# A sixth output turn by seven products, and x handed over turned and normalised by rows

### What is the reference?

```python
h   = rmsnorm(layernorm(x)) * ln_weight
q   = h @ w_q.T;  k = ctx @ w_k.T;  v = ctx @ w_v.T          # 32 heads of 128
p   = softmax(where(mask, q @ k.T + position_bias, -inf))     # masked rows give 0
x   = x + tanh(g_xattn) * (layernorm(x) + (p @ v) @ w_out.T)
y   = layernorm(x)
out = x + tanh(g_ffn) * (y @ W_base.T + b_base
                         + top2-weighted sum over 8 experts of (y @ A.T) @ B.T)
```

### What was edited?

Turns 2 to 7 now go by seven (six turns), and two turns of two heads remain behind them instead of four. The weight forms of the extra turn are made between groups 4 and 6, from buffers of their own, and stored from one place. The turns back write the bank into which the next tile's products accumulate, so that there is one add for both. x comes a second time from DRAM, turned by the host's layout; the mean and scale of each token are stored to DRAM as rows, read back broadcast over the partitions, and x is normalised in place by VectorE. The last stage's base weights are loaded into the freed q buffers and split together at head 30, and TensorE's wait for them moves to the first base product.

```diff
-TURNS = (2, 2, 4, 4, 4, 4, 4, 2, 2, 2, 2)
-BY_SEVEN = range(2, 7)
+TURNS = (2, 2, 4, 4, 4, 4, 4, 4, 2, 2)
+BY_SEVEN = range(2, 8)
...
-    made = n - 1 - BY_SEVEN[-1]
-    return [(kind, n - 1, t) for t in range(B) for kind in ("tile", "back")
-            if kind == "tile" or made == 1 + t // HALF]
+    return [("both" if n - 1 == BY_SEVEN[-1] + 1 else "tile", n - 1, t) for t in range(B)]
...
-        for i in range(C + 1):
-            pieces_at[LAST - 1 - C + i] += [("last", i)]
+        pieces_at[LAST - 1] += [("head", LAST), ("last", C)] + [("last", c) for c in range(C)]
+        pieces_at[LAST] = []
...
+            def store_rows():
+
+                sp.wait_ge(ln_chain, 5)
+                for k, src in enumerate((moments[:, :, 0], x_scale[:, :])):
+                    sp.dma_start(row_scr[k, :, :].rearrange("b p -> p b"), src,
+                                 allow_slow_non_contiguous=True).then_inc(rows_stored, 16)
...
+                    if g == V_GROUPS:
+                        sp.wait_ge(rows_stored, 32)
+                        load_row(0, 0)
+                        load_row(1, 0)
+                        load_row(0, 1)
+                        for blk in (B11, B21):
+                            load_xT(blk)
...
-            def normalise(b):
-                n = B + b
-                dve.wait_ge(x_loaded[n % 3], 16 * (n // 3 + 1))
-                dve.tensor_scalar(x_ring[n % 3][:, :], x_ring[n % 3][:, :], moments[:, b, 0:1], x_scale[:, b:b + 1],
-                                  ALU.subtract, ALU.mult).then_inc(x_normed, 1)
+            def normalise(n, blk):
+
+                r, half = blk // 2, blk % 2
+                dve.wait_ge(t_loaded[blk], 16 if blk == B11 else 32)
+                dve.wait_ge(rows_loaded, 48 if half == 0 else 64)
+                for c in range(2):
+                    ins = dve.tensor_tensor(t_raw[blk][:, c, :], t_raw[blk][:, c, :], x_rows[0][half], ALU.subtract)
+                ins.then_inc(x_made, 1)
+                dve.wait_ge(x_made, X_STEPS * n + 1)
+                for c in range(2):
+                    at = 2 * r + c
+                    dve.scalar_tensor_tensor(out=t_raw[blk][:, c, :], in0=t_raw[blk][:, c, :],
+                                             scalar=ln_w_sb[:, at:at + 1], in1=x_rows[1][half],
+                                             op0=ALU.mult, op1=ALU.mult).then_inc(x_made, 1)
...
+                side_lo(g, "A")
+                for n, blk in X_BLOCKS.get(g, ()):
+                    normalise(n, blk)
                 for t in range(PLACES):
                     make_c22(g, t)
...
-            def turn_x(b):
-                n = B + b
-                pe.wait_ge(x_normed, b + 1)
-                pe.wait_ge(c12_made, placed(V_GROUPS + b // 2 - 1, 2 + b % 2))
-                for c in range(C):
-                    ins = pe.transpose(extra[2 + b % 2][:, c * P:(c + 1) * P], x_ring[n % 3][:, c * P:(c + 1) * P],
-                                       ident[:, :])
-                ins.then_inc(x_turned, 1)
...
-                    ins = pe.transpose(bank[:, q * P:(q + 1) * P], acc_seven[:, blk, q % 2, at], ident[:, :])
-                ins.then_inc(out_projected, 1)
+                    pe.matmul(bank[:, q * P:(q + 1) * P], acc_seven[:, blk, q % 2, at], ident[:, :], start=q == 0,
+                              stop=False, is_transpose=True, skip_group_check=True)
...
-                if kind == "tile":
-                    return put_out(n, i, bank, turn)
                 if kind == "unit":
                     return put_unit(n, i, bank, turn)
-                put_back(i, bank)
-                return turn
+                if kind == "both":
+                    put_back(i, bank)
+                return put_out(n, i, bank, turn, start=kind == "tile")
...
+                if t == 0:
+                    pe.wait_ge(piece_lo_made, len(split))
...
-            pe.wait_ge(piece_lo_made, len(split))
```

More of the change, by code:

```diff
@@ L45 @@
 LO_BY_POOL = (S_P1, S_P2, S_P4)
+X_STEPS = 3
+X_BLOCKS = {V_GROUPS: ((0, B11),), V_GROUPS + 1: ((1, B21),), V_GROUPS + 2: ((2, B12), (3, B22))}
 DVE_RING = 6
-TURNS = (2, 2, 4, 4, 4, 4, 4, 2, 2, 2, 2)
-BY_SEVEN = range(2, 7)
+TURNS = (2, 2, 4, 4, 4, 4, 4, 4, 2, 2)
+BY_SEVEN = range(2, 8)
 PAIRS = 2
@@ L70 @@
 W_OUT_PLACES = 4
-W_TURNS = {2: 0, 3: 1, 8: 2, 9: 3, 10: 4}
+W_TURNS = {2: 0, 3: 1, 8: 3, 9: 4, 10: 5}
 W_BEFORE_X = 2
+SIDE = 2
+SIDE_STEPS = (S_P1, S_P2, S_P4, S_P5, S_P7, S_P6, S_P3)
+SIDE_AT = {(4, "C"): S_P1, (4, "B"): S_P2, (5, "A"): S_P4, (5, "C"): S_P5, (5, "B"): S_P7, (6, "A"): S_P6,
+           (6, "C"): S_P3}
 TURN_OF = [n for n, size in enumerate(TURNS) for _ in range(size)]
@@ L114, with in_forms @@
 COUNT = {item: m for m, item in enumerate(WORK)}
+def in_forms(n):
+    return n % 2 == 0 if n < BY_SEVEN[0] else (n - BY_SEVEN[-1]) % 2 == 0
 def done_with(n):
-    return 1 + max(COUNT[item] for item in work_behind(n + 1) if item[0] != "back")
+    return 1 + max(COUNT[item] for item in work_behind(n + 1))
 def form_table():
@@ L162, in placed, with program @@
     return PLACES * g + t + 1
-def program(nc, x, ctx, mask, gates, bias, ln_w, w_v, w_k, w_q, w_o, w_base, b_base, w_ag, w_b, out):
+def program(nc, x, xT, ctx, mask, gates, bias, ln_w, w_v, w_k, w_q, w_o, w_base, b_base, w_ag, w_b, out):
     with ExitStack() as stack:
@@ L175, in program @@
         v_scr = nc.dram_tensor("v_scr", (H // 4, P, B, 4 * P), F32).ap()
+        row_scr = nc.dram_tensor("row_scr", (2, B, P), F32).ap()
         wo_scr = nc.dram_tensor("wo_scr", (len(BY_SEVEN), STEPS, P, 2, BANK), F32).ap()
@@ L221, in program @@
             act_out = [s1(f"act_out{i}", [P, BANK]) for i in range(PLACES)]
+            x_rows = [[x_ring[0][:, :], x_ring[2][:, :]], [x_ring[1][:, :], x_ring[0][:, :]]]
         with ExitStack() as second:
@@ L283, in program @@
             sem(n) for n in ("x_stats_made", "x_moments_made", "ln_chain", "ln_pow"))
-        x_normed, x_turned, x_copied = (sem(n) for n in ("x_normed", "x_turned", "x_copied"))
+        rows_stored, rows_loaded, x_made = (sem(n) for n in ("rows_stored", "rows_loaded", "x_made"))
         wo_loaded, form_summed, form_hi_made, form_lo_made = (
@@ L331, in program, with stores, of_side @@
         wo_out = [t_raw[3], t_sum[0], t_sum[1], t_raw[1]]
+        def stores(k, m):
+            plain = m - (m > SIDE)
+            return plain if k == 3 else 2 * plain + (STEPS if k == 2 and m > SIDE else 0)
         def out_at(m, i):
-            return (3, m) if i == S_P3 else (i % 3, 2 * m + i // 3)
+            if m == SIDE:
+                return 2, stores(2, m) + SIDE_STEPS.index(i)
+            return (3, stores(3, m)) if i == S_P3 else (i % 3, stores(i % 3, m) + i // 3)
+        side_a11, side_a12 = wo_raw[:, 0, :], wo_raw[:, 1, :]
+        side_a21, side_a22 = t_sum[0][:, 0, :], t_sum[0][:, 1, :]
+        side_from = {S_P1: side_a11, S_P2: side_a12, S_P4: side_a22, S_P5: side_a22, S_P7: side_a21, S_P6: side_a22,
+                     S_P3: side_a12}
+        def of_side(i):
+            return STEPS * SIDE + SIDE_STEPS.index(i) + 1
         pieces_at = {h: [("head", h)] for h in STANDARD}
-        for i in range(C + 1):
-            pieces_at[LAST - 1 - C + i] += [("last", i)]
+        pieces_at[LAST - 1] += [("head", LAST), ("last", C)] + [("last", c) for c in range(C)]
+        pieces_at[LAST] = []
         split = [piece for h in STANDARD for piece in pieces_at[h]]
+        first_base = split.index(("last", 0))
         piece_of_head = {h: split.index(("head", h)) for h in STANDARD}
@@ L346, in pieces_of, with raw_place @@
             return [split.index(piece) for piece in pieces_at.get(h, [])]
+        def raw_place(n):
+            kind, i = split[n]
+            if kind == "last" and i < C:
+                return qT[i // 2][:, (i % 2) * D:(i % 2 + 1) * D]
+            return wo_raw[:, n % 2, :]
         def w_base_place(i):
@@ L357, in piece_place @@
                 j = i - FIRST_OF[TURN_OF[i]]
-                if TURN_OF[i] % 2 == 0:
+                if in_forms(TURN_OF[i]):
                     return w_ring[j][:, 0, :].bitcast(F32R), w_ring[j][:, 1, :].bitcast(F32R)
@@ L367, in attn_place @@
             j = h - FIRST_OF[TURN_OF[h]]
-            both = forms if TURN_OF[h] % 2 == 0 else attn_std
+            both = forms if in_forms(TURN_OF[h]) else attn_std
             return both[:, 2 * j, :], both[:, 2 * j + 1, :]
@@ L480, in load_x_tile, with load_row, load_xT @@
                 if n >= 3:
[L481 to L485, removed]
+                    sp.wait_ge(x_stats_made, n - 3 + 1)
+                sp.dma_start(x_ring[n % 3][:, :], x[n, :, :]).then_inc(x_loaded[n % 3], 16)
+            def store_rows():
[3 more added lines that the diff above has]
+                                 allow_slow_non_contiguous=True).then_inc(rows_stored, 16)
+            def load_row(k, half):
+                row = row_scr[k, HALF * half:HALF * (half + 1), :].rearrange("b p -> (b p)")
```

(145 more changed lines are left out.)

### What did one profiled run look like?

One profiled execution on the slowest core, in us unless ns is written; L12 is line 12 of the kernel. 1 busy time (PEld: TensorE's weight loads), 2 busy tenths in 40 slices (PEclk: granted clock), 3 DMA queues, 4 the chain that ended last, 5 costly groups with the idle time before them and its releaser, 6 DMA issues. The chain is left out here.

```text
span 829.1 us, 13349 instructions
## 1 busy us (share of the span) xinstructions
PE 819.5 (99%) x4310; PEld 692.2 (83%) x4310; DVE 544.1 (66%) x1307; ACT 454.0 (55%) x1098; POOL 441.7 (53%) x315
## 2 busy tenths in 40 slices
PE   8999999999999999999999999999999999999998
PEld 7788888888888888888888898888888888888886
DVE  5976486934443495747574476877777777666675
ACT  4745363645354554636363676677766765546332
POOL 0187446361625364453521566877776776464465
PEclk9999999999999999999999999999999999999999
DMA  7465869866363618596769798878787778642011
GB/s 253 134 222 202 280 223 360 286 245 230 125 218 134 218 62 304 212 333 240 293 238 316 273 368 258 275 257 292 260 294 272 267 253 292 189 143 64 0 39 64
DMA packets 105827, 186.35 MB, mean 225 GB/s; under 512 B 8480, under 2 KB 50592, under 8 KB 105760
## 3 DMA queue, kind: packets, MB, share of 16 engines
q1 hardware_dynamic: 105760, 185.52, 64.6%
HBM read 114.71 MB, written 70.78 MB: 224 GB/s over the span
## 5 line engine op out<-in xcount | busy, mean ns | idle before, releaser
L717 POOL TENSOR_TENSOR w_lo<-w_raw,w_hi 128x1024 fp32r<-128x1024 f32 x33 | 81.7, 2476 | 195.3 <-ACT w_hi L864 195.3
L999 ACT ACTIVATE probs<-probs,neg_max 128x128 f32<-128x128 f32 x256 | 99.3, 390 | 43.7 <-DVE neg_max L1412 43.3
L753 POOL TENSOR_TENSOR probs<-probs,prob_scale 128x512 f32<-128x512 f32 x64 | 66.6, 1040 | 86.0 <-DVE prob_scale L1423 84.0
L864 ACT ACTIVATE w_hi<-w_raw 128x1024 fp32r<-128x1024 f32 x59 | 62.4, 1059 | 71.0 <-PE extra L1721 58.9
L1719 PE MATMUL chain<-t_hi,w_hi 128*128 128x512 f32 x256 | 100.0, 391 | 0.0
L1721 PE MATMUL chain<-t_hi,w_lo 128*128 128x512 f32 x256 | 99.6, 389 | 0.0
L1720 PE MATMUL chain<-t_lo,w_hi 128*128 128x512 f32 x256 | 99.6, 389 | 0.0
L745 POOL TENSOR_TENSOR full_bias<-mask_bias,pos_bias 128x1024 f32<-128x1024 f32 x32 | 76.5, 2391 | 35.4 <-DVE neg_max L1412 17.5
L1719 PE MATMUL extra<-t_hi,w_hi 128*128 128x512 f32 x192 | 74.9, 390 | 0.0
L1720 PE MATMUL extra<-t_lo,w_hi 128*128 128x512 f32 x192 | 74.7, 389 | 0.0
L1721 PE MATMUL extra<-t_hi,w_lo 128*128 128x512 f32 x192 | 74.7, 389 | 0.0
(11 more groups left out here) (225 smaller groups left out, 2075.4 us busy)
## 6 DMA issues: line engine op xcount, KB each, us to landing
w_ring<-wo_scr SPq DMA_DIRECT2D x35, 512.0 KB, 5.8
kT<-k_scr SPq DMA_DIRECT2D x32, 512.0 KB, 4.2
qT<-q_scr SPq DMA_DIRECT2D x32, 512.0 KB, 5.4
v<-v_scr SPq DMA_DIRECT2D x32, 512.0 KB, 4.4
v_scr<-dve_out SPq DMA_DIRECT2D x48, 256.0 KB, 4.4
k_scr<-dve_out SPq DMA_DIRECT2D x48, 256.0 KB, 2.5
q_scr<-dve_out SPq DMA_DIRECT2D x48, 256.0 KB, 4.0
wo_scr<-t_sum SPq DMA_DIRECT2D x20, 512.0 KB, 3.4
```

The source lines that it names most:

```text
L717: pool.tensor_tensor(w_lo[i][:, :], w_from[i][:, :], w_hi[i][:, :].bitcast(F32), ALU.subtract).then_inc(w_lo_made[i], 1)
L753: pool.tensor_tensor(probs[p][:, a:b, :], probs[p][:, a:b, :], prob_scale[:, p, a:b].unsqueeze(2).broadcast_to([P, HALF, P]), ALU.mult).th ...
L864: act.activation(w_hi[i][:, :], w_from[i][:, :], ACT.Copy).then_inc(w_hi_made[i], 1)
L999: ins = act.activation(probs[p][:, b, :], probs[p][:, b, :], ACT.Exp, bias=neg_max[:, p, b:b + 1], scale=-1.0, accum_out=sums[:, p, b:b + 1])
```

### What were the times without the change?

| What | Value |
|---|---|
| median of 3 runs | 830.96 us |
| profiled execution, time / span | 830.9 / 829.1 us |
| TensorE busy (PE) | 819.5 us, 99% |
| VectorE, ScalarE, GpSimd busy | 544.1, 454.0, 441.7 us |
| granted TensorE clock | 0.999 |
| DMA | 186.35 MB, mean 225 GB/s |

### What was expected?

TensorE was taken to set the time where the change acts, so work leaving it shortens the end: 3.5, 2.7 and 1.5 us sum to 7.7 us, less 0.2 us for small waits, giving 823.5 us, range 821.6 to 826.3.

### Did it help?

Run time stayed within half a per cent, up by 0.26%.

The changed kernel takes 832.86 us (median of 10 runs, 831.96 to 833.9) against 830.91 us of the kernel before (10 runs, 830.11 to 831.38): ratio 1.0026, 95% interval 1.0018 to 1.0034. It is slower by 1.95 us, where 823.5 us was forecast. The profiled execution was the slowest of the ten, 833.9 us; its span is 832.1 us.

A forecast was written before the change was run, and what follows sets the result against it.

The forecast's parts named there:

- the turns of x: Projections: the 32 turns of x leave TensorE, 0.88 us four times, saving 3.5 us.
- 12 products: Turning heads by seven instead of two: 84 products instead of 96 on TensorE, at 0.23 us each, saving 2.7 us.
- the turns back: The 32 turns back write the following tile's bank, losing a wait and restart: about 0.5 us, three times, saving 1.5 us.
- what was added: Groups 4 to 6: VectorE's passes over x and weights, 27 us estimated, against about 20 us idle in each group.
- 0.2 us for waits: Allowance of 0.2 us left in the forecast for small waits.
- The danger: Group 4: 4-byte row store holds load queue, VectorE waits before C22, TensorE idles ten us or more: 834 us; slower 0.05.
- The late burst: Late weights come in one burst at head 30, six to eight microseconds ahead of use, about level with remaining products.

### Why was the prediction wrong?

**The main cause: two stores of 4 KB in 4-byte pieces.** The forecast was 823.5 us, 832.86 us were measured. The means and scales of the tokens were stored by columns, one piece per value. The stores took 10.5 and 12.4 us to land and cut the DMA rate to 30 GB/s for ten microseconds. With the same stores in pieces of 32 bytes, in about 4.5 us each, the kernel took 823.49 us instead of 832.86, with TensorE idle for none of the 7.3 us it lost in group 4 of the projections (that run normalises x with other values than each token's own, and shows the time only). The Trainium skill, "DMA: Bandwidth & Descriptors", section "Rules for kernel authors", says that a transfer whose last dimension is not contiguous becomes one descriptor per element. The trace agrees: from 160 to 184 us the changed kernel has 2268 packets under 512 bytes, for stores of 2048 values, and 622 with the 32-byte pieces.

**How 8 KB reached TensorE.** Queues that work in order passed the delay on. The stores of the weight forms, issued behind the row stores, landed late; the load queue stood for 9.9 us before the load of the extra turn's weights, which needs them; the loads of the rows (the means and scales read back) and of x, which need neither, stood behind it. VectorE stood for 12.34 us before the passes that normalise x, and behind those stood the adds for C22, one block of the group's result, which empty the banks that TensorE's last step in the group, P3, writes. Each link cut alone gives most back: cheap row stores 823.49 us, the extra turn's weights loaded behind x 825.59 us, the adds ahead of the passes 827.05 us. The last leaves the most because the delay also goes other ways: in that run ScalarE stood for 12.28 us before the split of the k weights, and TensorE kept three waits of 1.7 us together.

**The idle time cost more than its length.** Undisturbed, with the 32-byte pieces, TensorE takes 16.32 us from the start of step P6 to that of P3, and 5.44 us from P3 to the next group's P1. In the changed kernel these were 24.07 us (177.36 to 201.43) and 8.20 us (201.43 to 209.63): 7.75 us for the wait and 2.76 us because the granted clock behind it was 0.50, the 1.2 GHz level, from 201.4 to 206.7 us. The Trainium skill, "TensorE: Matmul & The Clock Gate", Part 1, names an idle state at 1.2 GHz and a busy one at 2.4 GHz; the rows agree. Together it lost 10.5 us in the profiled execution, the slowest of the ten; by the medians the loss is 9.4 us (832.86 against 823.49).

**The savings were sized right.** The forecast took 3.5 us off for the turns of x, 2.7 us for 12 products and 1.5 us for the turns back, 7.7 us. Measured: step P1 of group 4, where the turns of x stood, shrinks from 6.33 us (160.65 to 166.98) to 5.44 us (161.04 to 166.48), 0.89 us, and so in each of the next three groups, 3.6 us in all; from the first attention product to the end it is 353.96 against 349.62 us, 4.34 us for the other two together (4.2 forecast), which no run takes apart. Saved 7.9, lost 10.5, and 0.4 us of a later start of group 4 make the 3.0 us between the profiled spans; that start lay at 160.65 us before and from 160.37 to 161.24 us in the changed kernel and its three variants. The run with the 32-byte pieces, at 823.49 us, fits the sum as well.

**The step that failed is the one on what was added.** It priced the new work of VectorE, the passes over x and over the extra weights, as busy time (27 us against 60 us idle, so free) and left 0.2 us for waits, where TensorE waited 7.3 us and lost 10.5 us. VectorE's busy time indeed grew by only 11.4 us (544.1 to 555.5), and it stood idle right before the adds. What had to be priced is when the data for these passes arrive, since they stand ahead of adds that TensorE needs. The danger was even named, and with the right mechanism: the row store in 4-byte pieces, VectorE waiting in front of C22, 834 us. But it got a chance of 0.05, and no times were worked out for its links. That 834 us lies close to the 832.86 us measured is in part luck: it stood for ten us or more of idle time, where 7.75 us for the wait and 2.76 us at the half clock were measured. The kernel before showed how little room there was: its own stores of weight forms in that place took 9 to 10 us from issue to landing, and even with the 32-byte pieces the first add behind the passes ends only 1.7 us before P3 starts.

**What held, and what stays open.** The late burst of the last stage's base weights at head 30 cost nothing that shows: TensorE's waits in the last stage are those of before (0.9 us and 0.5 us for VectorE's tiles hwT_lo and hw, in both). That the piece size and not the order of the addresses makes the stores slow was not tried apart: the edit changes both.

### What carries over to other kernels?

Work moved to an engine with idle time is free only if its input is there when its turn comes: for each new instruction ahead of one that the limiting engine needs, work out the landing time of its data through every in-order queue, not its length. Weigh a small transfer by its pieces, since two of 4 KB held up everything issued behind them here, and issue loads with nothing to wait for ahead of those that wait. When a gain fails to appear, look first for one long wait in the slices; here the savings were all there, and a single hole in one group had taken them.

### What did the runs show of the hardware that was not expected?

Two stores of 4 KB each, in 4-byte pieces, kept the DMA engines' busy share at 0.36 over ten microseconds, so the engines look idle while little passes: 30 GB/s, against 304 GB/s in the same ten microseconds with 32-byte pieces. Issuing behind them slowed as well: two stores of 512 KB took 5.08 us to issue, and 2.03 us with the 32-byte pieces. After its 7.3 us of idle time TensorE ran at the granted clock 0.50 for about 5 us; in the run with a wait of 1.7 us the stretch from 187 to 223 us shows 1.00.
